# The low part of each expert's down weights: subtracted on GpSimd between its scatters in place of VectorE

## What was changed

The function that cuts the down weights moves, with its wait and its semaphore, from VectorE's program to GpSimd's. GpSimd does it for experts 0 and 1 before the first scatters, and then for expert q+1 ahead of the scatters of expert q.

```diff
             @block.gpsimd
             def _(pool):
+                def cut_down(q):
+                    pool.wait_ge(down_rounded, q + 1)
+                    nc.gpsimd.tensor_tensor(down_low[:, q % 2], w_down[:, q % WR], down_high[:, q % 2].bitcast(F32), ALU.subtract).then_inc(down_cut, 1)
+
                 nc.gpsimd.memset(hidden[0:P - HALF, :, 1, :], 0.0).then_inc(cleared, 1)
+                cut_down(0)
                 for q in range(KINDS):
+                    if q + 1 < KINDS:
+                        cut_down(q + 1)
                     for t in range(FIRST[q], FIRST[q + 1]):
...
-                def cut_down(q):
-                    dve.wait_ge(down_rounded, q + 1)
-                    nc.vector.tensor_tensor(down_low[:, q % 2], w_down[:, q % WR], down_high[:, q % 2].bitcast(F32), ALU.subtract).then_inc(down_cut, 1)
-
...
                     gated(q, UP)
-                    cut_down(q)
                     cut_hidden(q)
```

## The program it belongs to

```python
topk_w, topk_ids = jax.lax.top_k(softmax(x @ gate_w.T), 8)
topk_w = topk_w / (topk_w.sum(axis=-1, keepdims=True) + 1e-20)
# sorted_tokens: the tokens of expert 0, then of expert 1, ...
g = jax.lax.ragged_dot(sorted_tokens, jnp.swapaxes(w_gate, 1, 2), group_sizes)
u = jax.lax.ragged_dot(sorted_tokens, jnp.swapaxes(w_up, 1, 2), group_sizes)
h = jax.nn.silu(g) * u
out = jax.lax.ragged_dot(h, jnp.swapaxes(w_down, 1, 2), group_sizes)
y = (unsorted.reshape(B * S, 8, D) * topk_w[..., None]).sum(axis=1)
```

## Baseline

| what | value |
|---|---|
| time, median of 3 runs (lowest to highest) | 988.1 us (986.87 to 988.91) |
| the profiled execution: its own time, and its span | 992.57 us, 990.7 us |
| PE, DVE, ACT, POOL busy | 810.8, 700.4, 582.1, 381.9 us |
| expert stage | about 318 to 650 us |
| the down subtraction on VectorE (L1611, 128x512, x64): shortest, median, longest | 682, 684, 732 ns |
| the scatters on GpSimd (L1384, x166): busy, mean | 159.2 us, 959 ns |
| PE idle ahead of the gate matmuls (L1431): in all, released by VectorE's token cut | 7.6 us, 5.9 us |
| a VectorE Newton step (L112, 128x2) at 10.02 us, while GpSimd runs a memset (4.54 to 11.46 us) | 0.16 us |

### Profiler output for the unedited kernel

How to read it: one execution, slowest core, us unless ns; L and a number is a source line. 1 busy time by engine, 2 the same in 40 slices (tenths; PEclk the granted TensorE clock), 3 DMA queues, 4 the chain that set the end, 5 groups by cost and what they waited for, 6 DMA issues and landing times. The chain is left out here.

```text
span 990.7 us, 20556 instructions
## 1 busy us (share of the span) xinstructions
PE 810.8 (82%) x6437; PEld 663.5 (67%) x6437; DVE 700.4 (71%) x2019; ACT 582.1 (59%) x1281; POOL 381.9 (39%) x397
## 2 busy tenths in 40 slices
PE   1248788888764999999999999915689999899998
PEld 0114454554553899999998989913567777678887
DVE  5746988875663778888889999835877877736533
ACT  3526655556233778888888888831255655645343
POOL 4430166667770355454554444423334500021100
PEclk9999977778896999999999999965799999999999
DMA  6697786643498768887888887755787743200001
GB/s 232 203 289 251 235 266 197 207 154 140 174 301 244 216 210 245 244 251 228 249 252 265 263 247 225 218 204 194 213 236 209 184 126 91 94 1 23 9 13 44
DMA packets 109872, 189.33 MB, mean 191 GB/s; under 512 B 18432, under 2 KB 80640, under 8 KB 107456
## 3 DMA queue, kind: packets, MB, share of 16 engines
q1 hardware_dynamic: 85808, 134.61, 46.8%
q0 software_dynamic: 15632, 41.83, 11.6%
q10 hardware_dynamic: 8320, 11.53, 3.2%
HBM read 117.52 MB, written 70.12 MB: 189 GB/s over the span
## 5 line engine op out<-in xcount | busy, mean ns | idle before, releaser
L1384 POOL DMA_INDIRECT expert_outs<-ex_result,ex_places x166 | 159.2, 959 | 184.8 <-ACT ex_result L1534 78.5
L650 ACT ACTIVATE a_probs<-a_ps 128x512 f32<-128x512 f32 (+1 forms) x256 | 133.1, 539 | 90.9 <-PE a_ps L510 52.2
L938 POOL DMA_INDIRECT expert_rows<-rt_rows,rt_idx x128 | 126.3, 986 | 112.2 <-DVE rt_rows L1038 75.0
L1431 PE MATMUL ex_ps<-ex_x_high,ex_gu_high 128*128 128x256 f32 (+10 forms) x384 | 125.9, 328 | 7.6 <-DVE ex_x_low L1595 5.9
L1433 PE MATMUL ex_ps<-ex_x_high,ex_gu_low 128*128 128x256 f32 (+10 forms) x384 | 115.7, 301 | 0.0
L1432 PE MATMUL ex_ps<-ex_x_low,ex_gu_high 128*128 128x256 f32 (+10 forms) x384 | 115.7, 301 | 0.0
L591 DVE TENSOR_REDUCE a_negmax<-a_ps 128x2 f32<-128x512 f32 x128 | 84.9, 685 | 37.0 <-PE a_ps L493 36.7
L588 DVE TENSOR_REDUCE a_blockmax<-a_ps 128x3 f32<-128x384 f32 x128 | 70.1, 552 | 40.7 <-PE a_ps L496 39.0
L1447 PE MATMUL ex_ps<-ex_down_high,ex_hidden_high 128*128 128x256 f32 x332 | 94.8, 286 | 1.0 <-ACT ex_result L1534 0.7
L1448 PE MATMUL ex_ps<-ex_down_low,ex_hidden_high 128*128 128x256 f32 x332 | 93.8, 283 | 0.0
L1449 PE MATMUL ex_ps<-ex_down_high,ex_hidden_low 128*128 128x256 f32 x332 | 93.7, 282 | 0.0
(11 more groups left out here) (321 smaller groups left out, 2255.8 us busy)
## 6 DMA issues: line engine op xcount, KB each, us to landing
w_gu<-in_w_gu_dram SPq DMA_DIRECT2D x64, 384.0 KB
rows<-expert_rows SPq DMA_DIRECT2D x121, 176.0 KB
gathered<-expert_outs SPq DMA_DIRECT2D x16, 1024.0 KB, 5.6
expert_rows<-rt_blank ACTq DMA_DIRECT2D x8, 1408.0 KB, 6.8
stacked_keys<-k_stack SPq DMA_DIRECT2D x32, 192.0 KB, 4.4
w_down<-in_w_down_dram SPq DMA_DIRECT2D x64, 96.0 KB
stacked_keys<-k_stack SPq DMA_DIRECT2D x32, 128.0 KB, 4.1
w_down<-in_w_down_dram SPq DMA_DIRECT2D x64, 64.0 KB
```

The costliest lines, as they stand in the source:

```text
L650: nc.scalar.activation(probs[:, s, 0:cols], ps[:, 2 + s % 2, 0:cols], ACT.Exp, scale=scale).then_inc(exped, 1)
L938: nc.gpsimd.indirect_dma_start(k.sorted, bass.IndirectOffsetOnAxis(ap=self.idx[:, 2 * m + j, s:s + 1], axis=0), self.rows[:, m % ROUTE_RIN ...
L1384: nc.gpsimd.indirect_dma_start(k.outs, bass.IndirectOffsetOnAxis(ap=places[0:n_rows, t:t + 1], axis=0), result[0:n_rows, t % R], None).the ...
L1431: pe.matmul(bank, high, x_high[:, u, c, 0:tokens], start=(c == 0), stop=False)
```

## Forecast, written ahead of the run

The tensor engine was taken as nearly full in the expert stage (busy 154.8 of 160 us), leaving at most about 5 us to win. Sum: 988.1 - 0.5 + 3 = 990.6 us, range 986.0 to 997.0.

## Measured

The kernel needs nearly the same time, 0.45% more.

| | before | after |
|---|---|---|
| time, median of 20 runs of each, taken in turn (lowest to highest) | 986.98 us (984.1 to 993.52) | 991.75 us (986.96 to 1000.13) |
| the profiled execution: its own time, and its span | 992.57, 990.7 us | 990.40, 988.6 us |
| expert stage, from the first to the last gated product (starts of L1607, now L1614) | 325.5 us; 323.9 in a second trace | 327.3 us; 327.1 in a second trace |

The ratio is 1.0045, 95% interval 1.0025 to 1.0066: slower by about 4.4 us, and 2.5 to 6.5 us by the interval. The two profiled executions stand the other way round, so the spans are of no use here; the expert stage has to be read by itself. A gated product is VectorE's multiplication of gate and up values that forms an expert's hidden values; it is done in two parts, and the start of the second counts here.

What follows compares the result with a forecast made beforehand.

Steps and rivals of the forecast that it cites:

- the work taken from VectorE: Expert stage: removing VectorE's 0.69 us subtraction per expert, 44 us over 64, was to gain 0 to 1 us.
- VectorE's steps with two SBUF operands wait for GpSimd: Expert stage: VectorE's hidden subtraction was to wait for GpSimd's, slipping from 622.31 to 622.8, by about 0.5 us.
- The way to no loss that the forecast named: GpSimd's subtraction before the hidden subtraction in nearly every expert, PE regaining a microsecond or two: 987 us; no separate chance.
- 1.13 us were taken from the preparation: GpSimd's added subtraction per expert: two of the same width took 2.26 us in the preparation, 1.13 us each.
- the spreading of the loss: Loop between VectorE and ScalarE: 0.1 to 0.2 us for each of 21 experts of 160 to 224 columns, 2 to 4 us.
- the idle time behind the hidden subtraction: VectorE was to have 0.25 us idle ahead of the next weight subtraction; the rest of the slip lengthens the loop.
- GpSimd was taken to be on time in every expert: GpSimd free of scatters at 621.50, its subtraction running from about 621.6 to 622.8; getting ahead again as the loop stretches.
- The chance of slower: Whole kernel: slower by over 0.2% 0.46, within 0.2% 0.36, faster by over 0.2% 0.18.

## Review

### Why the forecast held, and which step of it did not

**The main cause.** GpSimd's subtraction reads SBUF, and while it runs, VectorE's subtractions with two SBUF operands are held up (one took 1.61 us in place of 0.42). In five of 64 experts the subtraction comes late, because GpSimd itself is late, and the hold pushes back the subtraction of the gate and up weights that the loop between VectorE and ScalarE waits for. Those five cost 3.4 us of the expert stage (323.9 to 327.3 us from its first to its last gated product, VectorE's multiplication that forms an expert's hidden values). In the others there is no hold (19 hidden subtractions kept their time) or it fits into idle time, but for 0.1 to 0.2 us in all over the last experts.

A second cost comes at the end: the last expert's subtraction stands on GpSimd ahead of its last four scatters, and the last scatter begins 6.9 to 7.3 us behind the last gated product in place of 5.75. Together, from the first gated product to the last scatter, that is 4.3 and 4.9 us in two traces; the time rose by 0.45%, 4.4 us with an interval of 2.5 to 6.5. No run takes the second cost away alone.

With GpSimd's subtraction kept and TensorE's wait for it taken away, the kernel was 0.44% (0.23 to 0.64) slower and the same five experts were long. With a write of the same length in place of the subtraction, three of the five were as before, one was 0.12 us longer and one, where TensorE waited 1.96 us for GpSimd, 1.73; the ratio was 1.0009 (0.9978 to 1.0041).

| GpSimd's subtraction for expert | began after the gated product | VectorE's weight subtraction later than before by | next period longer by |
|---|---|---|---|
| 32 | 0.83 us | 0.24 us | 0.12 us |
| 33 | 0.98 | 0.72 | 0.59 |
| 46 | 2.91 | 1.19 (the end of its second part) | 1.16 |
| 47 | 1.12 | 0.91 | 0.86 |
| 56 | 0.87 | 0.67 | 0.65 |
| the others | at most 0.49 | 0.16 at most, in one trace | 0.16 at most, in one trace |

The last expert's subtraction is left out of the last line: it began 1.71 us after the gated product, with no period behind it; it is the second cost above.

**Point by point.** That the work taken from VectorE gains nearly nothing (0 to 1 us were forecast) held: with the subtraction on neither engine the ratio was 0.9991 (0.9965 to 1.0017) and the stage 323.93 us against 323.91. VectorE's next step waits for ScalarE's rounding either way (0.58 us of idle time ahead of it at 192 columns after the change).

That VectorE's steps with two SBUF operands wait for GpSimd, which was read from one row of the preparation, held: the hidden subtraction grew by 14.5 us over 64 experts. In an ordinary expert of 192 columns it was held for 0.39 us, where about 0.5 were forecast. The Trainium skill, "SBUF — State Buffer", section "Who interferes with whom", states that a VectorE instruction with two SBUF inputs contends with a GpSimd instruction that reads SBUF, not with one that only writes it. The traces agree: VectorE's hidden subtraction at 448 columns took 894 ns in the mean with the subtraction on GpSimd, and 626 with a write of the same length in its place. The way to no loss that the forecast named, GpSimd's subtraction ahead of the hidden subtraction in nearly every expert, came true in 17 experts of 64 only: there GpSimd began first and the hidden subtraction kept its time.

GpSimd's subtraction was mis-sized: 1.13 us were taken from the preparation, and it takes 1.30.

**The step that failed** is the spreading of the loss: 0.1 to 0.2 us in each of the 21 experts of 160 to 224 columns, and none in wider ones. Neither half was so. 18 of the 21 kept their periods (0.16 us longer at most, in one of two traces), and two of the five that did not are 256 columns wide. That the sum, 2 to 4 us, lies near what the stage lost (3.3) is luck: it was reached by a wrong spreading, and without the cost at the end of the stage. Three things were missed. First, the idle time behind the hidden subtraction was read as 0.25 us from the trace before. But the three short steps there, which fetch the next weights and places, run closer together when they are pressed: a hold of 0.39 us still left the weight subtraction at the same 2.17 us after the gated product. Second, the last subtraction's place ahead of the last scatters was not priced; it cost 1.1 to 1.6 us. Third, GpSimd was taken to be on time in every expert, from one stretch of trace. It is not:

- At 288 columns it has three scatters and one subtraction for each expert. With starts 1.3 us apart (0.96 to 1.0 of work and 0.3 of issue) and 1.30 for the subtraction that is about 5.2 us (an estimate from these rows) of a period of 5.39. When the periods shrink towards 4.9, it still has three scatters for an expert, and falls behind: experts 32 and 33.
- From the end of the stage's 126th scatter to the start of the 127th 5.0 us pass in all eight traces, of the kernel before too. The 127th is the 255th indirect DMA that GpSimd starts in the program. Before, only a result waited, in a ring of 8 tiles. After, the subtraction for expert 46 waits behind it.
- One scatter begins 0.3 us later behind its subtraction than those before it and takes 1.4 us in place of 1.0, and makes expert 56 late.

The chance of slower was put highest of the three, at 0.46, and the forecast of 990.6 us stands beside 991.75 measured. But it started from 988.1 us, where 20 runs gave 986.98: it forecast 2.5 us more, and some 4.4 were measured. With five experts' subtractions put back on VectorE the ratio was 0.9988 (0.9959 to 1.0017), although most of the hold remained (11.1 of 14.5 us): what the 59 others cost, the end of the stage included, is not clear of the noise.

What stays open: what GpSimd waits for ahead of the 127th scatter, and why one scatter is long. It was not tried. That the 1.1 to 1.6 us at the end of the stage pass on whole to the kernel's time is argued from the traces and not shown by a run.

### What to carry to other kernels

Work that sits in the shadow of another engine's step is free, and moving it gains nothing; look at when the step behind it could start before counting its busy time. An engine whose lateness was hidden by a ring is not a free engine: the first step placed on it that others wait for, or that holds a shared resource, inherits its pauses, so look for its longest pause and not for its mean idle time, and at what its last piece of work stands ahead of. When spans differ by more than the effect, compare the periods of a repeated unit one by one, and then what lies behind the last one: here five entries out of 63 held 3.4 us, and the end of the stage another 1.1 to 1.6.

### What the runs showed of the hardware that was not expected

A VectorE subtraction of 0.42 us that by the trace began 0.04 us ahead of GpSimd's subtraction was held all the same, to 1.61 us. Beside a write by GpSimd of 1.28 us, 128x1400 zeros, that began 0.01 us behind it the same step kept its 0.42 us. So GpSimd's being busy or writing is not what holds VectorE up; what is left is its reading of SBUF. VectorE's steps with one operand in PSUM kept their times beside GpSimd's subtraction, to 0.01 us: 52 gated products and 5 token cuts overlapped it in the trace after the change.

The 5.0 us ahead of the 127th scatter of the stage came in every trace at the same scatter, the 255th indirect DMA of the program on GpSimd, whatever else GpSimd had to do.
